# The last chunk of a scan kernel: its sums, the spread of its output, its buffers and the order behind the last step

**Profiler page.** How to read it: one execution, slowest core, us unless ns; L and a number is a source line. 1 busy time by engine, 2 the same in 40 slices (tenths; PEclk the granted TensorE clock), 3 DMA queues, 4 the chain that set the end, 5 groups by cost and what they waited for, 6 DMA issues and landing times.

```text
span 1258.6 us, 28766 instructions
## 1 busy us (share of the span) xinstructions
PE 970.8 (77%) x7162; PEld 850.8 (68%) x7162; DVE 1201.8 (95%) x6183; ACT 861.1 (68%) x2792; POOL 1003.9 (80%) x2107
## 2 busy tenths in 40 slices
PE   5778777777777777777777778777777777777797
PEld 4667666666666666666666667666666667666687
DVE  5999999999999999999999999999999999999961
ACT  4676677777777777777777777777777777776642
POOL 3799888888888888888888888888888888878752
PEclk9999999999999999999999999999999999999999
DMA  3411111101111101111110111110111111011000
GB/s 70 149 34 31 32 35 35 22 20 37 33 36 36 24 21 33 35 35 36 36 21 20 36 34 36 36 24 21 32 34 35 36 37 20 19 34 32 5 10 7
DMA packets 163126, 41.55 MB, mean 33 GB/s; under 512 B 135312, under 2 KB 152976, under 8 KB 162960
## 3 DMA queue, kind: packets, MB, share of 16 engines
q1 hardware_dynamic: 162112, 39.64, 14.4%
q10 hardware_dynamic: 848, 0.07, 0.0%
HBM read 28.46 MB, written 9.11 MB: 30 GB/s over the span
## 4 chain that ended last, share of the span: by engine, by line
DVE 88%; issue 7%; PE 3%; POOL 1%; ACT 0%; DMA 0%; ACTq 0%; SPq 0%; POOLq 0%
DVE S L936 20%; DVE Pk L905 20%; DVE delta L911 17%; DVE PS L919 10%; DVE PS L927 8%; DVE cst L964 3%; DVE gate_t L981 2%; DVE shift L972 1%; DVE bo L956 1%; DVE cmv L968 1%; PE PS L1280 1%; DVE PS L949 1%; DVE xpT L991 1%; DVE ss L1000 1%; PE PS L1501 1%
## 5 line engine op out<-in xcount | busy, mean ns | idle before, releaser
L466 POOL TENSOR_TENSOR bS<-S,vb_ring 128x96 f32<-128x96 f32 x1022 | 416.9, 408 | 191.6 <-DVE S L936 190.0
L625 ACT ACTIVATE G<-S,r_ring 128x96 f32<-128x96 f32 (+1 forms) x1024 | 406.5, 397 | 73.8 <-DVE S L936 9.2
L630 ACT ACTIVATE PS<-PS 128x96 f32<-128x96 f32 (+1 forms) x1024 | 267.8, 262 | 268.4 <-DVE PS L927 133.1
L1269 PE MATMUL PS<-bS,ident 128*128 128x96 f32 x1024 | 236.6, 313 | 237.3 <-DVE PS L919 234.1
L457 POOL TENSOR_TENSOR Pq<-S,q_ring 128x256 f32<-128x256 f32 x512 | 377.7, 738 | 0.7 <-DVE S L936 0.7
L1269 PEld LDWEIGHTS PS<-bS,ident 128*128 128x128 f32 x1024 | 152.9, 188 | 331.1 <-DVE PS L919 329.7
L936 DVE SCALAR_TENSOR_TENSOR S<-PS,r_ring,G 128x96 f32<-128x96 f32 (+1 forms) x1024 | 349.7, 341 | 1.5 <-ACT PS L630 1.3
L1280 PE MATMUL PS<-Pq,ident 128*128 128x128 f32 x2048 | 278.7, 280 | 30.9 <-POOL Pq L457 30.9
L919 DVE TENSOR_TENSOR PS<-delta,PS 128x96 f32<-128x96 f32 (+1 forms) x1024 | 293.7, 287 | 1.3
L905 DVE TENSOR_TENSOR Pk<-S,PS 128x96 f32<-128x96 f32 (+1 forms) x1024 | 287.0, 280 | 2.8 <-POOL Pk L447 0.7
L911 DVE TENSOR_REDUCE delta<-Pk 128x3 f32<-128x99 f32 (+1 forms) x1024 | 287.8, 281 | 1.4
(11 more groups left out here) (118 smaller groups left out, 1188.5 us busy)
## 6 DMA issues: line engine op xcount, KB each, us to landing
q_ring<-q_scratch SPq DMA_DIRECT2D x32, 256.0 KB
kn_ring<-kn_scratch SPq DMA_DIRECT2D x32, 256.0 KB, 3.0
vb_scratch<-vb_st SPq DMA_DIRECT2D x32, 128.0 KB, 4.8
vb_ring<-vb_scratch SPq DMA_DIRECT2D x32, 128.0 KB, 2.1
bo_own<-bo SPq DMA_DIRECT2D x252, 8.0 KB, 1.9
x_in<-x_dram SPq DMA_DIRECT2D x32, 64.0 KB
kn_scratch<-kn_st SPq DMA_DIRECT2D x126, 16.0 KB
out_dram<-o_st SPq DMA_DIRECT2D x31, 64.0 KB
```

The costliest lines, as they stand in the source:

```text
L466: nc.gpsimd.tensor_tensor(bS[:, HALF[h]], S[:, (g - 1) % SR, HALF[h]], vb_ring[:, c % 2, 1, HALF[h], s].unsqueeze(2).to_broadcast([P, ROWS ...
L625: nc.scalar.activation(G[:, HALF[h]], S[:, (g - 1) % SR, HALF[h]], ACT.Copy, scale=r_ring[:, c % 2, 1, s:s + 1]).then_inc(G_ready[h], 1)
L630: nc.scalar.activation(U[h], pre[h], ACT.Tanh).then_inc(U_ready[h], 1)
L1269: nc.tensor.matmul(PS[:, A, 0:ROWS[0] * N], ident[:, :], bS[:, HALF[0]].rearrange("p i j -> p (i j)"), start=False, stop=True, skip_group_ ...
```

**Starting point.**

- median of 3 runs: 1262.11 us (1261.55 to 1262.65)
- profiled execution, its own time: 1260.42 us
- its span in the profile: 1258.6 us
- VectorE busy: 1201.8 us (95%)
- TensorE busy: 970.8 us (77%)
- GpSimd busy: 1003.9 us (80%)
- ScalarE busy: 861.1 us (68%)
- end of the last step's last blend: 1212.35 us from the span's start
- issue of the last store: 1256.05 us
- mean granted TensorE clock: 0.996

**Task.**

```python
x = x + _layernorm(_L0_attn_ref(_layernorm(x)))     # x: 8 batch rows x 512 steps x 128
x = x + _layernorm(_L0_ffn_ref(_layernorm(x)))
# _L0_attn_ref: projections of silu(x @ W_in.T), then a scan over the 512 steps
def step(S, inp):                                    # S: batch x 4 blocks x 32 x 32
    logits_t, k_t, v_t, beta_t, q_t = inp
    ...
    delta = v_t - einsum('bnij,bnj->bni', S, kn)
    S_upd = tanh(beta_t[..., None] * S + delta[..., :, None] * kn[..., None, :])
    S_new = (1.0 - w) * S + w * S_upd
    Sq = einsum('bnij,bj->bni', S_new, q_t)
    block_out = Sq * (Sq * sigmoid(Sq))
    return S_new, einsum('bn,bnd->bd', sm, block_out)
# then outs @ W_out.T
# _L0_ffn_ref, hidden 512
h = silu(x @ w1.T * w1_s) * (x @ w2.T * w2_s)
h = gelu(h @ h1.T * h1_s)
h = gelu(h @ h2.T * h2_s)
return h @ w3.T * w3_s
```

**Patch.** In the last chunk: TensorE sums 15 of the 32 values of j, the first eight steps' part between steps 9 to 13 and the other eight steps' part behind the last step; VectorE sums the other 17 in one reduction, and TensorE adds that. `bo` and its eight transfers are replaced by two VectorE products that write `bo_own` from the readout and a masked copy of the softmax weights. The last chunk has its own `u`, `g1`, `g2` and `on` (`u_end`, `g1_end`, `g2_end`, `on_end`; the waits for a free buffer go with it). The lists behind the last step have a new order. The diff, cut:

```diff
@@ the sums of the last chunk, TensorE (was: sum_q(d, 0, N) behind the last step, into bank K0)
+        PE_SUMS = 15
+            def sum_q_last(half, j0, j1):
+                if j0 == 0:
+                    pe.wait_ge(q_used, (NC - 1) * CH + SR + (half + 1) * CH // 2)
+                cols = slice(half * CH * NI // 2, (half + 1) * CH * NI // 2)
+                ts = slice(half * CH // 2, (half + 1) * CH // 2)
+                for j in range(j0, j1):
+                    nc.tensor.matmul(tile_of(K0, 0)[:, cols], ident[:, :],
+                                     Pq[:, (NC - 1) % 2, j, ts].rearrange("p t i -> p (t i)"),
+                                     start=(half == 0 and j == 0), stop=True, skip_group_check=True)
+            def add_sum_rest():
+                pe.wait_ge(sq_rest_ready, 1)
+                nc.tensor.matmul(tile_of(K0, 0), ident[:, :], sq_rest[:, :], start=False, stop=True, skip_group_check=True
+                                 ).then_inc(sq_psum, 1)
-            STAND_IN_AT = {..., NC - 2: (9,), NC - 1: (9,)}
+            STAND_IN_AT = {..., NC - 2: (9,)}
+            SUM_LAST_AT = {9: (0, 5), 10: (5, 9), 11: (9, 11), 12: (11, 13), 13: (13, PE_SUMS)}
+                if k == NC - 1 and p in SUM_LAST_AT:
+                    sum_q_last(0, *SUM_LAST_AT[p])
@@ VectorE
+            def own_rows():
+                nc.vector.tensor_reduce(own[:, :], ident[:, :].rearrange("p (b q) -> p b q", b=B), AX.X, ALU.add
+                                        ).then_inc(own_ready, 1)
+            def own_weights(i):
+                bs = slice(i * B // 2, (i + 1) * B // 2)
+                if i == 0:
+                    dve.wait_ge(own_ready, 1)
+                nc.vector.tensor_tensor(r_own[:, bs], r_ring[:, (NC - 1) % 2, 2].unsqueeze(1).to_broadcast([P, B // 2, CH]),
+                                        own[:, bs].unsqueeze(2).to_broadcast([P, B // 2, CH]), ALU.mult
+                                        ).then_inc(r_own_ready, 1)
+            def sum_rest():
+                dve.wait_ge(q_used, T + SR)
+                nc.vector.tensor_reduce(sq_rest[:, :], Pq[:, (NC - 1) % 2, PE_SUMS:].rearrange("p j t i -> p (t i) j"),
+                                        AX.X, ALU.add).then_inc(sq_rest_ready, 1)
+            def readout_own(i):
+                rows = slice(i * NI // 2, (i + 1) * NI // 2)
+                if i == 0:
+                    dve.wait_ge(sq_b_ready, 2 * NC)
+                    dve.wait_ge(r_own_ready, 2)
+                    dve.wait_ge(y_psum, NC - 1)
+                nc.vector.tensor_tensor(
+                    bo_own[:, rows],
+                    tile_of(K0, 2).rearrange("p (t i) -> p i t", i=NI)[:, rows].unsqueeze(2).to_broadcast([P, NI // 2, B, CH]),
+                    r_own[:, :, :].unsqueeze(1).to_broadcast([P, NI // 2, B, CH]), ALU.mult).then_inc(bo_own_ready, 1)
+                if k == NC - 1:   # at (12, 0) own_rows(), at (13, 0) own_weights(0), at (14, 0) own_weights(1)
...
@@ VectorE behind the last step (a, b, c, d are the last four chunks)
             add_decayed(T - 1)
             blend(1, T - 1)
+            gate_products(0, b)
+            gate_products(1, b)
+            sum_rest()
             norm_row(NORM_Y, tile_of(Y_BANK[c], 0), y_psum, c + 1, c)
-            gate_products(0, b)
             norm_row(NORM_O, tile_of(DOWN_BANK[a], 0), o_psum, a + 1, a)
             norm_shift(NORM_Y, c)
-            gate_products(1, b)
+            readout(0, 0, d)
+            readout(0, 1, d)
+            readout_own(0)
+            readout_own(1)
             norm_shift(NORM_O, a)
             norm_row(NORM_X1, x1[:, c % X1R], x1_ready, c + 1, c)
             norm_shift(NORM_X1, c)
-            for part in range(2):
-                for i in range(2):
-                    readout(part, i, d)
-            gate_products(0, c)
-            gate_products(1, c)
             norm_row(NORM_Y, tile_of(Y_BANK[d], 0), y_psum, d + 1, d)
             norm_shift(NORM_Y, d)
             norm_row(NORM_X1, x1[:, d % X1R], x1_ready, d + 1, d)
             norm_shift(NORM_X1, d)
+            gate_products(0, c)
+            gate_products(1, c)
+            norm_row(NORM_O, tile_of(DOWN_BANK[b], 0), o_psum, b + 1, b)
+            norm_shift(NORM_O, b)
             gate_products(0, d)
             gate_products(1, d)
-            norm_row(NORM_O, tile_of(DOWN_BANK[b], 0), o_psum, b + 1, b)
-            norm_shift(NORM_O, b)
...
@@ TensorE behind the last step
             down_last(a)
-            sum_q(d, 0, N)
-            transpose_x1n_last(c)
+            sum_q_last(1, 0, PE_SUMS)
             hidden1_last(b, 0, half)
-            gates_last(c)
+            add_sum_rest()
             hidden1_last(b, half, whole)
-            ups_last(c)
             project_last(d)
             hidden2_last(b, 0, half)
-            hidden1_last(c, 0, half)
+            transpose_x1n_last(c)
             hidden2_last(b, half, whole)
+            gates_last(c)
+            ups_last(c)
             transpose_x1n_last(d)
-            hidden1_last(c, half, whole)
+            down_last(b)
             gates_last(d)
             ups_last(d)
-            down_last(b)
-            hidden2_last(c, 0, half)
+            hidden1_last(c, 0, whole)
             hidden1_last(d, 0, whole)
-            hidden2_last(c, half, whole)
+            hidden2_last(c, 0, whole)
             hidden2_last(d, 0, whole)
             down_last(c)
             down_last(d)
@@ ScalarE behind the last step
             squash(1, T)
             copy_up(b)
+            sq_tanh_of(d)
             y_norm_last(c)
             o_norm_last(a)
+            gelu1_last(b)
             x1_norm_last(c)
-            sq_tanh_of(d)
+            y_norm_last(d)
             copy_x1nT_last(c)
-            spread_bo_rest(d)
+            gelu2_last(b)
+            x1_norm_last(d)
             gate(c)
-            gelu1_last(b)
             copy_up(c)
-            y_norm_last(d)
-            x1_norm_last(d)
             copy_x1nT_last(d)
-            gelu2_last(b)
-            gelu1_last(c)
             gate(d)
             copy_up(d)
             o_norm_last(b)
+            gelu1_last(c)
             gelu1_last(d)
             gelu2_last(c)
             gelu2_last(d)
@@ GpSimd behind the last step
             state_q(T - 1)
+            up_product(0, b)
+            up_product(1, b)
             inv_sqrt(NORM_Y, c)
             inv_sqrt(NORM_O, a)
             residual(c)
-            up_product(0, b)
+            inv_sqrt(NORM_X1, c)
             result(a)
-            inv_sqrt(NORM_X1, c)
-            up_product(1, b)
-            up_product(0, c)
-            up_product(1, c)
             inv_sqrt(NORM_Y, d)
             residual(d)
             inv_sqrt(NORM_X1, d)
+            up_product(0, c)
+            up_product(1, c)
+            inv_sqrt(NORM_O, b)
             up_product(0, d)
             up_product(1, d)
-            inv_sqrt(NORM_O, b)
             result(b)
@@ own buffers: the waits that go
-                if c >= NC - 3:
+                if NC - 3 <= c < NC - 1:
                     pool.wait_ge(h1_psum, c)            # up_product, u or u_end
-                gelu(g1, h1_psum, g1_ready, c, h2_psum)
+                gelu(g1_end, h1_psum, g1_ready, c)      # c == NC - 1
-                gelu(g2, h2_psum, g2_ready, c, o_psum)
+                gelu(g2_end, h2_psum, g2_ready, c)      # c == NC - 1
-                    act.wait_ge(o_staged, c)            # o_norm_last, c == NC - 1, on or on_end
```

More of the change, by code:

```diff
@@ L132, in sandwich @@
         on = sb("on", P, D)
+        u_end = sb("u_end", P, MH, P)
+        g1_end = sb("g1_end", P, MH, P)
+        g2_end = sb("g2_end", P, MH, P)
+        on_end = sb("on_end", P, D)
+        own = sb("own", P, B)
+        r_own = sb("r_own", P, B, CH)
+        sq_rest = sb("sq_rest", P, CH * NI)
         o_st = sb("o_st", P, D)
@@ L260, in sandwich @@
         bo_spread = sem("bo_spread")
+        own_ready = sem("own_ready")
+        r_own_ready = sem("r_own_ready")
+        sq_rest_ready = sem("sq_rest_ready")
+        bo_own_ready = sem("bo_own_ready")
         y_psum = sem("y_psum")
@@ L367, in load_r, with spread_bo @@
                                .unsqueeze(1).to_broadcast([B * NB, IG, 3 * CH])).then_inc(r_in[c % 2], 16)
-            def spread_bo(c, rows=range(B)):
+            def spread_bo(c):
                 sync.wait_ge(bo_ready, 2 * (c + 1))
@@ L375, in spread_bo @@
                     sync.wait_ge(bo_own_zeroed, 1)
-                for b in rows:
-                    own = slice(b * NB * IG, (b + 1) * NB * IG)
-                    sync.dma_start(bo_own[own, :, b], bo[own]).then_inc(bo_spread, 16)
+                for b in range(B):
+                    rows = slice(b * NB * IG, (b + 1) * NB * IG)
+                    sync.dma_start(bo_own[rows, :, b], bo[rows]).then_inc(bo_spread, 16)
             def store_out(c):
@@ L425, in _ @@
             store_out(NC - 4)
```

(53 more changed lines are left out.)

**Predicted.** VectorE was taken to pace the scan up to its last step, TensorE to set the end; 4.5 + 0.7 + 0.9 + 0.2, less 0.3 and about 0.3, gave 5.7 us, from 1262.1 to 1256.4 us, range 1254.2 to 1259.2 us.

**Effect.** About level: a run takes 0.49% less time than it did.

The changed kernel took 1256.05 us (median of 4 runs, 1255.98 to 1256.13), the kernel before 1262.38 us beside it (1261.55 to 1263.12). The ratio is 0.9951, 95% interval 0.9939 to 0.9964: 6.3 us less.

A forecast was written before the change was run, and what follows sets the result against it.

The forecast's parts named there:

- The row of TensorE sets the end behind the last step: Behind the scan's last step: the tail is TensorE's work, its few holes, and what follows its last product; no size given.
- The sum of the last chunk gives 3.7 to 5.4 us, put in at 4.5: TensorE's last-chunk sum: 32 full-width products, 7.41 us, shrink to 2.0 us or 3.7 us behind the last step.
- VectorE's reduction takes 2.8 us by an estimate from its small reductions, and TensorE covers it: Last-chunk sum, 2176 elements on VectorE: 2.8 us, beside TensorE's half and eight hidden products; TensorE waits some tenths at worst.
- The output projection starts near 1220: Behind the last step: without the spread by transfers, the projection that started at 1226.25 us should start near 1220.
- Own buffers give 0.7 + 0.9 + 0.2 = 1.8 us: Last chunk: TensorE's wait for g1 goes (0.7 us), the last Gelu starts earlier (0.9), own `on` is worth 0.2.
- 0.3 us lost in the scan: Scan up to its last step: three small added VectorE operations, one to each of three steps, cost at most 0.3 us.
- 0.3 us for new holes in the tighter order: Behind the last step: the tighter order opens new holes costing about 0.3 us, subtracted from the gain.
- the masked product, credited with nothing: Last chunk's readout: the spread by transfers goes, but TensorE filled that wait with other products; no gain entered in the sum.

**Why the prediction was right.**

The change took 6.3 us off (1262.38 to 1256.05 us; 5.7 us and 1256.4 us were predicted). The main cause: behind the last step of the scan TensorE's row of products sets the end, and it became shorter by work taken out and by holes closed. The stretch from the first product of the last sum to the end of the span was 45.38 us and is 39.56 us. Of these 5.82 us:

- **Work taken from TensorE, about 3.2 us.** With TensorE summing all 32 values again and all else as changed, the kernel took 1259.54 us, 3.49 us more, and that stretch was 3.24 us longer. VectorE's reduction of the other 17 values took 3.90 us and was over before TensorE came to its result, so TensorE never waited for it.
- **Buffers, about 2.2 us.** The own buffers alone, put into the old kernel, made it 1260.21 us beside 1261.81 us, 1.60 us less, and the stretch 2.20 us shorter.
- **The masked product (VectorE writes `bo_own` itself, in place of eight transfers), about 0.4 us alone.** Put alone into the old kernel it gave 0.55 us by the medians, within their uncertainty, and 0.41 us in the stretch. The old order had products enough to fill all but 0.15 us of the wait for the transfers.

The three add up to 5.85 us in the traces, which leaves nothing for the new order by itself, if the last two, each measured alone in the old kernel, add up there; the two together were not run. With buffers and masked product in the new order, and TensorE still summing all 32 values, the stretch was 2.58 us shorter than before, and 2.20 and 0.41 are 2.61. Whether the shorter sum would gain as much in the old order is open. In the new order the other parts can't be left out: with the transfers back it took 1261.17 us (TensorE waited 3.54 us, and its next group, at 1.2 GHz, took 1.26 us longer), and with the shared buffers 1260.43 us. There the masked product is worth 5.1 us of that stretch (1.3 of them at the lower clock) and the buffers 4.2 us, against 0.4 and 2.2 in the old order, so a part's worth measured in one order says little of its worth in another.

The steps of the prediction, one by one:

- *The row of TensorE sets the end behind the last step.* Right: of 3.63 us of products put back 3.24 reached the end of the trace (3.49 us by the medians).
- *The sum of the last chunk gives 3.7 to 5.4 us, put in at 4.5.* This is the mis-sized term: it was 3.63 us of TensorE's work (7.41 us before, 3.56 and 0.22 us after), 3.24 us of it at the end. The upper part of the range rested on products of 64 columns costing half of those of 128. They cost the same: 15 of them took 3.56 us, 0.119 us a record, and 15 full-width ones in their place 3.62 us with the stretch to the end unchanged. The part of the sum put between the steps therefore bought nothing. The Trainium skill says in "TensorE: Matmul & The Clock Gate", Back-to-back issue gap, that in a stream of weight loads and products the spacing is set by both. The trace agrees: at either width 30 loads of 128 columns go with the 30 records.
- *VectorE's reduction takes 2.8 us by an estimate from its small reductions, and TensorE covers it.* It took 3.90 us, 1.8 ns an element where the small ones gave 1.2; TensorE covered it all the same. The Trainium skill says in "SBUF — State Buffer", Door 1, that SBUF is read in lines of 16 bytes and that larger strides cost. This reduction reads elements 512 bytes apart, which fits, and one of 128 neighbouring elements into 8 sums took 0.28 us, on the line of the small ones; no run here has the large one at another stride, so the cause isn't shown.
- *The output projection starts near 1220.* It started at 1221.82, 1.3 us of it because that profile's last blend came 1.3 us later.
- *Own buffers give 0.7 + 0.9 + 0.2 = 1.8 us.* Right in kind: put alone into the old kernel they gave 1.6 us by the medians, 2.2 in the trace. A wait also costs TensorE the start behind it, which I had not counted: with the shared buffers back in the new order a wait of 1.63 us put the groups behind it off by 1.91 us.
- *0.3 us lost in the scan.* Too much: the last chunk, from its first blend's start to its last, took 36.14 to 36.15 us in three traces with the three added operations and 36.03 and 36.08 us in two without them. In the three other traces it took 36.52, 36.64 and 36.76 us; each of them has a short stretch at a granted clock of 0.50 in that chunk, and the longest of the three is of a kernel without the added operations.
- *0.3 us for new holes in the tighter order.* About right: with TensorE summing all 32 values the row behind the sum was 0.56 us shorter, 0.22 of it the extra product and 0.34 the starts behind short waits.

That the total came within 0.4 us of the measured one owes something to chance: the sum was put 0.9 us too high, and three terms made up for it: the masked product, credited with nothing (0.4 us), the starts behind the holes (0.4 us, 2.2 against 1.8) and the scan, which lost 0.1 and not 0.3 us.

The medians fell by 6.3 us and the stretch by 5.8. Much of the rest goes with TensorE's granted clock in the scan. The changed kernel's four runs had a mean of 0.999 or 1.0. Of 43 later runs of the kernel before, the ten at 0.999 took 1261.53 to 1261.81 us, 5.5 to 5.8 us above 1256.05 us, and the 17 at 0.997 or below 1261.94 to 1263.18 us (the 16 at 0.998: 1261.10 to 1262.91 us, so the clock is not all). The traces fit: over 773.1 to 776.5 us the clock of the kernel before was 0.51, and the chunk around it took 37.71 us against 37.33 to 37.35 us in the seven others, which had full clock there or, in one, 0.95. Why such stretches come in some executions and not in others is open, and with it whether their absence in the changed kernel's runs was chance; three of the experiments' traces have one in their last chunk.

Not run: the shared sum alone and the new order alone, in the old kernel.

**What to carry to other kernels.**

Where one engine's row of work is closed up to the end, count what you take out of that row and what stands still in it, and give the work to an engine that is idle there; a transfer or a buffer wait costs only what the order behind it can't fill, so its worth belongs to an order and is not a fixed number: here the same eight transfers cost 0.4 us in one order and 5.1 us in the other. Before you split a product by its columns to do half of it early, look whether its records get shorter: with weights of 128 columns loaded for each, they did not. Value a wait in a product row by the distance of the group starts, not by the wait alone. And where a few us are at stake, compare runs of equal mean granted clock, or a stretch of the trace, beside the medians.

**What the hardware showed that I had not expected.**

- An fp32 product with 64 moving columns took as long as one with 128: 0.119 against 0.116 to 0.121 us a record.
- VectorE reduced 2176 elements a partition, read 512 bytes apart, in 3.90 us, 1.8 ns each, while reductions of 99 and 165 elements differ by 1.2 ns an element.
- Executions of one scan differed by 0.13%: ten chunks took 371.43 us in one profile and 371.84 to 371.96 us in seven, with the mean product of state and key at 280 ns against 281 to 283, and ScalarE's operations unchanged.
- A wait of 3.54 us in TensorE's row was soon followed by 3.2 us at a granted clock of 0.51.
- Stretches at half clock also stand inside the scan, where TensorE's longest wait was about 1.1 us: over 773.1 to 776.5 us of the kernel before the clock was 0.51. A last chunk with one took 36.5 to 36.8 us, one without 36.0 to 36.2 us.
